# Weights in PSUM, three banks of sums and no unread products: the second edge pass of a graph kernel

**Profiler page.** One profiled execution on the slowest core, in us unless ns is written; L12 is line 12 of the kernel. 1 busy time (PEld: TensorE's weight loads), 2 busy tenths in 40 slices (PEclk: granted clock), 3 DMA queues, 4 the chain that ended last, 5 costly groups with the idle time before them and its releaser, 6 DMA issues.

```text
span 2398.3 us, 46928 instructions
## 1 busy us (share of the span) xinstructions
PE 2085.7 (87%) x11098; PEld 1631.5 (68%) x11098; DVE 1442.4 (60%) x5846; ACT 1308.3 (55%) x5137; POOL 1186.7 (49%) x1244
## 2 busy tenths in 40 slices
PE   4788788887487778888799999999899999999998
PEld 3456555565244444454378888888799999999997
DVE  7788777778377767666256576657533444333443
ACT  4677777776345545544256575657654444434443
POOL 4777777750577777774577777776120000000000
PEclk9997777779678878778899798969999999999999
DMA  3232333345545555553444444444720100000002
GB/s 107 66 87 75 104 104 105 104 125 170 151 125 142 138 135 139 139 138 100 111 108 106 117 116 107 117 114 111 303 96 16 31 28 28 20 16 20 28 28 67
DMA packets 195201, 236.35 MB, mean 99 GB/s; under 512 B 65616, under 2 KB 155214, under 8 KB 194798
## 3 DMA queue, kind: packets, MB, share of 16 engines
q0 software_dynamic: 50176, 131.74, 21.2%
q1 hardware_dynamic: 138964, 98.67, 13.7%
q10 hardware_dynamic: 5786, 2.88, 0.4%
HBM read 186.94 MB, written 46.19 MB: 97 GB/s over the span
## 4 chain that ended last, share of the span: by engine, by line
PE 54%; issue 3%; DVE 2%; POOL 1%; DMA 1%; ACT 0%; SPq 0%; DVEq 0%; ACTq 0%
PE banks L3214 11%; PE banks L3210 11%; PE banks L2276 7%; PE banks L2332 4%; PE banks L1916 4%; PE banks L3216 4%; PE banks L2820 2%; PE banks L2333 2%; PE banks L2335 2%; POOL arena L234 1%; PE banks L3240 1%; DMA arena<-gat_table,arena 1%; PE banks L1918 1%; PE banks L2298 0%; PE banks L2308 0%
## 5 line engine op out<-in xcount | busy, mean ns | idle before, releaser
L3210 PE MATMUL banks<-counts,u_parts 128*128 128x448 f32 x1323 | 488.8, 369 | 3.1 <-DVE u_parts L3347 3.1
L3214 PE MATMUL banks<-counts_even,u_parts 128*128 128x448 f32 x1323 | 485.7, 367 | 0.0
L234 POOL DMA_INDIRECT arena<-value_table,arena x392 | 378.1, 965 | 210.3 <-DMA ed_table<-arena 91.1
L234 POOL DMA_INDIRECT arena<-gat_table,arena x392 | 398.5, 1017 | 159.1 <-issue 89.6
L234 POOL DMA_INDIRECT arena<-h_table,arena x392 | 380.2, 970 | 140.7 <-issue 93.9
L3398 DVE CAST counts_even<-counts 128x448 fp32r<-128x448 bf16 x450 | 163.1, 391 | 317.5 <-PE banks L3214 288.6
L1916 PE MATMUL banks<-arena 128*128 128x265 f32 x784 | 310.6, 509 | 3.8 <-DVE arena L1799 2.7
L3210 PEld LDWEIGHTS banks<-counts,u_parts 128*128 128x128 f32 x1323 | 249.1, 188 | 24.5 <-ACT arena L2837 3.3
L3214 PEld LDWEIGHTS banks<-counts_even,u_parts 128*128 128x128 f32 x1323 | 249.2, 188 | 21.6 <-DVE counts_even L3398 0.3
L929 PEld LDWEIGHTS banks<-arena 128*128 128x128 f32 x784 | 173.5, 253 | 123.6 <-issue 116.2
L3320 ACT ACTIVATE counts_even<-counts 128x896 fp32r<-128x896 bf16 x123 | 117.4, 955 | 207.2 <-PE banks L3214 194.8
(11 more groups left out here) (326 smaller groups left out, 4369.6 us busy)
## 6 DMA issues: line engine op xcount, KB each, us to landing
arena<-ed_table SPq DMA_DIRECT2D x784, 0.5 KB
arena<-turned_rows SPq DMA_DIRECT2D x27, 448.0 KB, 3.2
adj_rows<-arena SPq DMA_DIRECT2D x5, 2400.0 KB, 10.1
counts<-adj_rows SPq DMA_DIRECT2D x1, 7200.0 KB
sums_rows<-arena SPq DMA_DIRECT2D x49, 132.5 KB
adj_rows<-arena SPq DMA_DIRECT2D x4, 1600.0 KB, 8.6
arena<-h_table,arena POOLq DMA_INDIRECT x392
arena<-value_table,arena POOLq DMA_INDIRECT x392
```

What stands on the lines that cost most here:

```text
L234: return e.indirect_dma_start(into, None, table, bass.IndirectOffsetOnAxis(ap=index.bitcast(U32), axis=0))
L3210: e.matmul(banks[:, 2 * r, 0:HALFW], weight, C_odd[:, w0:w0 + HALFW], start=start, stop=stop)
L3214: x = e.matmul(banks[:, 2 * r + 1, 0:HALFW], weight, tile(n), start=start, stop=stop)
```

**Old kernel.**

| what | value |
|---|---|
| median of 3 runs | 2404.31 us (2397.61 to 2406.9) |
| profiled execution, its own time | 2400.02 us |
| span of its trace | 2398.3 us |
| mean granted TensorE clock over the span | 0.885 of full speed |
| busy: PE, DVE, ACT, POOL | 2085.7, 1442.4, 1308.3, 1186.7 us |
| sums of the second pass (L2332), first to last start | 1191 to 1702 us |
| first gather in setup's wake | 25.09 us |
| last gather of the second pass | 1669.56 us |

**Task.**

```python
x = x + L0(relu(layernorm(x)));  x = x + L1(relu(layernorm(x)))
x = x + L2(relu(layernorm(x)));  x = x + L3(relu(layernorm(x)))   # L3: ten diffusion steps
# inside L2, per layer and head h
e = leaky_relu(es[src] + ed[dst], 0.2)
z = exp(e - segment_max(e, dst)[dst])
att = z / max(segment_sum(z, dst)[dst], 1e-16)
out_h = segment_sum(att[:, None] * Wh[src], dst)
# beside the heads: relu(segment_sum(w / deg[dst] * (x @ W)[src], dst))
```

**Patch.** In the second pass ScalarE copies a batch's weights to PSUM bank 1, and `spread` reads them there. The sums rotate over three banks in place of four, and a chunk is stored six chunks behind its sums in place of seven. The unread products behind the sums stay until period 7, where the first block of nodes begins, and there are none from then on. `split` waits by VectorE's own semaphore. In setup the scales of each part of the layer norm come right behind its variances' roots, ahead of the casts of the edge lists.

```diff
--- before.py
+++ after.py
@@ -429,21 +429,20 @@
                 do(e.tensor_scalar(slot_mask, iota_w[:, 0:BC], win_row, None, ALU.is_equal))
                 do(e.tensor_tensor(add_parts, add_parts, ident[0:27, 18:27], ALU.add))
                 norm.variances(e, 0)
+                norm.scales(e, 0)
+                norm.variances(e, 1)
                 e.wait_ge(edges_s, 48)
                 e.tensor_copy(sf, raw["s"]).then_inc(rel_made, 1)
-                norm.scales(e, 0)
-                norm.variances(e, 1)
+                norm.scales(e, 1)
+                norm.variances(e, 2)
                 e.wait_ge(edges_d, 48)
                 do(e.tensor_copy(df, raw["d"]))
-                norm.scales(e, 1)
-                norm.variances(e, 2)
+                norm.scales(e, 2)
                 settle()
                 for t in range(T - 1):
                     e.tensor_scalar(rf[:, t, :], df[:, t, :], df[:, t, 0:1], None, ALU.subtract)
                 e.tensor_scalar(rf[:, T - 1, :], df[:, T - 1, :], df[:, T - 1, 0:1], None, ALU.subtract).then_inc(rel_made, 1)
                 for j, (v, o, t, n) in enumerate(turns):
-                    if j == T:
-                        norm.scales(e, 2)
                     e.wait_ge(turned_edges, j + 1)
                     e.tensor_copy(o[:, t * P:t * P + n], banks[:, j % 4, 0:n]).then_inc(table_copied, 1)
                 e.wait_ge(turned_edges, len(turns) + 1)
@@ -1550,9 +1549,10 @@
         e2_ex, e2_m1, e2_m2, e2_less, e2_exp, e2_back, e2_a = (sem(f"e2_{k}") for k in ("ex", "m1", "m2", "less", "exp", "back", "a"))
         e2_spread, e2_mm, e2_kept, e2_shared, e2_acc, e2_sacc = (sem(f"e2_{k}") for k in ("spread", "mm", "kept", "shared", "acc", "sacc"))
         e2_windows = sem("e2_windows")
+        e2_near = sem("e2_near")
         of_windows = [sem(f"e2_windows{k}") for k in range(3)]
         e2_next, e2_masks = sem("e2_next"), sem("e2_masks")
-        e2_hi, e2_rest, e2_mid, e2_split = (sem(f"e2_{k}") for k in ("hi", "rest", "mid", "split"))
+        e2_hi, e2_split = sem("e2_hi"), sem("e2_split")
         SLOTS, AFTER, LEAD, PER = 10, 11, 2, 3
 
         r2_weighed, r2_evicted, r2_stored, r2_scores = (sem(f"r2_{v}") for v in ("weighed", "evicted", "stored", "scores"))
@@ -2082,8 +2082,9 @@
             NGR = -(-NC // PER)
             last_of = lambda g: min(PER * g + PER, NC) - 1
 
-            NBK = 4
-            bank_of = lambda c: (4, 5, 6, 1)[c // PER % NBK]
+            NBK, LAG_OUT = 3, 6
+            weights_near = banks[:, 1, 0:BC * (H + 1)].rearrange("p (c h) -> p c h", h=H + 1)
+            bank_of = lambda c: (4, 5, 6)[c // PER % NBK]
             sums_in = lambda c: banks[:, bank_of(c), 0:PS].rearrange("p (h w) -> p h w", w=HS)[:, :, c % PER * WIN:c % PER * WIN + WIN + 1]
             weights_in = lambda c: banks[0:3 * (H + 1), bank_of(c), PS + c % PER * WIN:PS + c % PER * WIN + WIN + 1]
             nb0, nc0 = NBATCH, NC
@@ -2208,13 +2209,12 @@
                 def spread(c):
                     b, j = divmod(c, BC)
                     k4, k3 = b % R4, b % R3
-                    e.wait_ge(e2_a, nb0 + b + 1)
-                    e.wait_ge(e2_less, nb0 + b + 1)
+                    e.wait_ge(e2_near, b + 1)
                     e.wait_ge(e2_windows, b + 1)
                     if c >= RS:
                         e.wait_ge(e2_mm, nc0 + c - RS + 1)
                     e.tensor_tensor(S[c % RS], OH[b % RO][:, j, :].unsqueeze(1).broadcast_to([P, H + 1, WIN + 1]),
-                                    A[k3][:, j, :].unsqueeze(2).broadcast_to([P, H + 1, WIN + 1]), ALU.mult).then_inc(e2_spread, 1)
+                                    weights_near[:, j, :].unsqueeze(2).broadcast_to([P, H + 1, WIN + 1]), ALU.mult).then_inc(e2_spread, 1)
 
                 def split(b):
                     k3 = b % R3
@@ -2222,10 +2222,10 @@
                     e.wait_ge(e2_hi, b + 1)
                     if b:
                         e.wait_ge(e2_split, b)
-                    e.tensor_tensor(RST, A[k3], hi, ALU.subtract).then_inc(e2_rest, 1)
-                    e.wait_ge(e2_rest, b + 1)
-                    e.tensor_copy(mid, RST).then_inc(e2_mid, 1)
-                    e.wait_ge(e2_mid, b + 1)
+                    rest = dve_own.do(e.tensor_tensor(RST, A[k3], hi, ALU.subtract))
+                    e.wait_ge(dve_own.sem, rest)
+                    middle = dve_own.do(e.tensor_copy(mid, RST))
+                    e.wait_ge(dve_own.sem, middle)
                     e.tensor_tensor(lo, RST, mid, ALU.subtract).then_inc(e2_split, 1)
 
                 def share(g):
@@ -2342,7 +2342,7 @@
                             busy(512, 512, 512)
                         if c is not None:
                             sums(c)
-                            busy(512, *(() if p >= min(nodes.begins) else (256,)))
+                            busy(*(() if p >= min(nodes.begins) else (512, 256)))
                         nodes.pe_at(e, p, q)
                         if q == 1 and p < NBATCH:
                             turn(p)
@@ -2412,6 +2412,13 @@
                     e.wait_ge(e2_a, nb0 + b + 1)
                     e.wait_ge(e2_less, nb0 + b + 1)
                     e.activation(AP[k3][:, :, 0, :], A[k3], ACT.Copy).then_inc(e2_hi, 1)
+
+                def weights_copied(b):
+                    if b:
+                        e.wait_ge(e2_spread, nc0 + BC * b)
+                    e.wait_ge(e2_a, nb0 + b + 1)
+                    e.wait_ge(e2_less, nb0 + b + 1)
+                    e.activation(weights_near, A[b % R3], ACT.Copy).then_inc(e2_near, 1)
 
                 def keep_shared(g):
                     c = last_of(g)
@@ -2437,12 +2444,14 @@
 
                 for p in range(NBATCH + 4):
                     for q in range(SLOTS):
+                        if q == 1 and 3 <= p < NBATCH + 3:
+                            weights_copied(p - 3)
                         c = sums_at.get(SLOTS * p + q)
                         if c is not None:
                             if c % PER == 0 and c:
                                 keep_shared(c // PER - 1)
-                            if c >= 7:
-                                store(c - 7)
+                            if c >= LAG_OUT:
+                                store(c - LAG_OUT)
                         if q == 0 and p < NBATCH:
                             windows_alone(p)
                         if q == 2 and p < NBATCH:
@@ -2460,7 +2469,7 @@
                             turned_back(p - 2)
                             high_part(p - 2)
                 whole = PER * (NGR - 1)
-                for c in range(NC - 7, whole):
+                for c in range(NC - LAG_OUT, whole):
                     store(c)
                 keep_shared(NGR - 1)
                 for c in range(whole, NC):
```

**Outcome.** The kernel now needs 4.9% more time.

The changed kernel takes 2516.41 us (median of 4 runs, 2511.07 to 2521.36) against 2402.15 us before (also of 4 runs): a ratio of 1.0488, 95% interval 1.0446 to 1.053 (the two medians alone give 1.0476). By the medians that is 114.3 us slower. The span of its trace is 2518.3 us, and the mean granted TensorE clock over it is 0.80 of full speed, where it was 0.885.

What follows compares the result with a forecast made beforehand. The prediction took GpSimd's gathers to pace the second pass, at 10.6 us a batch. Its terms, 6 + 4 + 1.5 - 3, gave 8.5 us less and a time of 2396 us, range 2378 to 2416.

Steps and rivals of the forecast that it cites:

- What bounds the pass: Second pass: GpSimd's gathers set the pace, 1.32 us a gather and 10.6 us a batch of eight.
- The unread products as filler: Second pass: most of the 360-odd unread products, 0.23 us each, are hidden behind gathers and count only behind the last.
- The clock as a rival: Second pass: half clock in half of batches, 1.8 us each, gives 45 us and 2440 us; slower had chance 0.18.
- The tail: Behind the last gather: some 28 chunks without unread products, at 0.23 us each, take 6 us less.
- The gathers: Second pass: weights read from PSUM may shorten gathers from 1.017 towards 0.965 us; 4 us counted, 20 at most.
- The ties to ScalarE: Second pass: the new copy and third bank tie VectorE and TensorE closer to ScalarE, costing 3 us.
- Setup: Setup: the reciprocal no longer waits behind the cast of the sources, and rows and first gathers follow; 1.5 us less.

**Why the prediction was wrong.**

The whole change cost 114.3 us; taking the unread products alone out of the kernel before made it take 2504.55 us against 2397.99, which is 106.6 us. Putting them alone back into the changed kernel gave 2415.05 us. In the changed kernel, which has them up to about 1235 us, the clock was lost at about 1229 us; with them kept up to about 1463 us it was lost at about 1469 us, and one run took 2444.29 us.

- **What bounds the pass.** The prediction said that GpSimd's gathers pace it, at 10.6 us a batch. That held for the kernel before. In the changed kernel GpSimd waits 163.4 us on TensorE for room in the ring, and gathers repeat every 13.0 us a batch (those at 1700.01 and 1726.13 us are two batches apart).
- **The unread products as filler.** This is the step that failed. The prediction treated each as 0.23 us of work hidden behind the gathers, which counts only in the tail, and its sum had no term for the clock. That term measured 106.6 us. The products had a use that no busy time shows: with them the clock returned after each fall, at the longest after some 37 us in the kernel before, and without them it never did within the pass. The changed kernel ran from 1230 to 1820 us at 0.50.
- **The clock as a rival.** The prediction named it, with 12.4 us of TensorE work a batch at half clock, and that size was near (13.0 us). It gave half clock to half of the batches, 45 us in all, and little weight to the case, on the ground that the first pass kept 0.83 with gaps. From 1080 to 1140 us that pass has no unread products either, but it runs other products (265 columns), and its clock did not carry over to this stage. An estimate from the traces, 45 batches at 13.0 in place of about 10.4 us, gives a loss of 117 us. So such a batch was sized nearly right, but it took 2.6 us and not 1.8 more than the gathers need, and it came some 45 times and not 25.
- **The tail.** The 6 us less behind the last gather did not come: the tail is itself at half clock, and from the last gather to the last sums it takes 60 us in place of 33.
- **The gathers.** The prediction counted 4 us, and 20 at most, for shorter gathers with the weights in PSUM. The mean fell from 1.017 to 0.959 us; with the unread products put back it was 0.973 us, 17 us over the 392 gathers. With the weights still in SBUF and only the unread products out it was 1.012 us, at the same half clock. So the gain was there, and larger than counted, but it was not passed on: in the kernel with the products put back the last sums start 550.7 us behind the pass's first gather, against 549.4 before. There the clock fell again behind the last gather, to 0.50 until about 1685 us, and VectorE waited for the weights' copy; how much each took was not isolated. The Trainium skill, in "SBUF — State Buffer", section "SBUF: two separate sides", says that VectorE with two SBUF inputs and GpSimd reading SBUF can hold each other off at a shared pair of ports; the 1.012 and 0.973 us agree with it, and no run here looks at the port itself.
- **The ties to ScalarE.** The prediction charged 3 us for the copy and the third bank. With the unread products put back, all the rest of the change is 0.66% slower than before (0.33 to 1.0%), some 16 us, and VectorE there waits 129.6 us for the copy, where it waited 49.3 us for ScalarE before. That this wait is the cause was not isolated.
- **Setup.** The prediction counted 1.5 us. The first reciprocal did come 1.59 us sooner, but VectorE then waited 1.70 us for the next part of x, whose statistics started at 10.92 us against 10.75 before; the first gather started at 25.13 against 25.09 us.

**What to carry to other kernels.**

Work that nobody reads can still be what brings TensorE back to its full clock, as it was here; before it goes, find an episode at half clock in the trace and ask what TensorE ran when the clock came back. Compare the granted clock with the busy share in each stage, and cost every product of a stage at both clocks before calling filler hidden. A wait taken out ahead of a loaded tile is worth no more than the time until that load lands.

**What the runs showed that was not expected.**

At half clock TensorE was busy 99.77 to 100 us of 100 in the changed kernel, for 590 us, and the clock did not rise. With the unread products it rose: in the kernel before after some 37 us at most, with TensorE busy 10.00 us of 10 at half clock, and in the changed kernel with the products put back after some 20 us, with TensorE less busy (9.67 us of 10). So the busy time of the profile does not tell the two cases apart; what TensorE ran does. The Trainium skill, in "TensorE: Matmul & The Clock Gate", section "HAM oscillation — how this bites in real kernels", tells of waits between groups of products that bring the clock down again. The changed kernel agrees in so far as its clock fell some 2 us behind a gap of 0.92 us; but in the run with the products kept up to about 1463 us a gap of 0.9 us at the same place left the clock full. With the unread products alone taken out, the clock fell in a stretch with 0.35 us of idle time in 10, so there waits were not much of it, and there the measurement decides. What in the mix of small products, weight loads and unread products the clock answers to was not taken apart.
